# Four passes in one program: semaphores that count on through all passes, and the later query squares on ScalarE

### What does this kernel compute?

```
x = x + tanh(g0) * norm(x) * decayed_sum_over_time(ctx**2)        # layer 0, then experts
x = x + tanh(g) * attention(norm(x), ctx); x = x + tanh(g) * moe(norm(x))   # layers 1, 2
q = norm_head(latents @ Wq); k, v = split([ln(ctx), latents] @ Wkv)         # layer 3
z = softmax(q @ norm_head(k).T) @ v @ Wout + ...; z = z + attention(rms(z))
x = x + tanh(g7) * (rms_last of (z + top-2 of 8 gelu experts with a capacity))
```

### What does the change do?

Semaphores are made once, each with its number of increments per pass. Every wait adds the passes gone by (`due`), and the opening's waits count one pass further (`ahead`). The clears, the barriers and the copy of x fall away, all passes stand in one program block, the last norm of a pass is worked step by step in the next pass's ffn0, and the fourth pass opens no fifth. The squares of query tiles 1 to 3 go from GpSimd to ScalarE.

```diff
+        def due(sem, n):
+            return n + now["block"] * total[sem.num]
+        def ahead(sem, n):
+            return n + (now["block"] + 1) * total[sem.num]
...
                 # turn_pairs
-                pe.wait_ge(rows_ready, 2 * turn + pair + 1)
+                if turn == 0:
+                    pe.wait_ge(opened, due(opened, 1))
+                else:
+                    pe.wait_ge(rows_ready, due(rows_ready, 2 * turn + pair - 1))
...
                     # ffn0, tensor
-                    turn_pairs(pe, prev, turn_no, xn_next)
+                    turn_pairs(pe, None, turn_no, xn_next)
+                    pe.wait_ge(c_taken, due(c_taken, 2))
+                    pe.wait_ge(kv1.v_ready, due(kv1.v_ready, TILES))
+                    if prev is not None:
+                        pe.wait_ge(prev, 8 * i)
                     pe.wait_ge(l0_loaded, 16)
...
                     # ffn0, gpsimd
-                    pool.memset(h_shared[:, :, 352:384], 0.0).then_inc(rest_cleared, 1)
-                    pool.wait_ge(comb_ready, 1)
+                    pool.wait_ge(comb_ready, due(comb_ready, 1))
+                    pool.memset(h_shared[:, :, 352:384], 0.0)
...
+                        if (t, g) == (0, 1) and i > 0:
+                            give_root(pool, 4)
...
                     # ffn0, vector
-                    dve.sem_inc(rows_ready, 2)
-                    dve.wait_ge(stored, 16 * i + 16)
-                    link(dve.tensor_copy(x[:, :, :], x_next[:, :, :]))
...
+                    last_rows = iter(()) if i == 0 else rms_last(dve, link)
                     for s in range(n + 2):
                         if s < n:
                             gate_up(s)
+                            some(last_rows, 1)
                             some(next_rows, 3)
+                        if s == 6 and i > 0:
+                            dve.wait_ge(stored, 16 * i)
...
-                            dve.scalar_tensor_tensor(x[:, t, :], banks[6 + t % 2][:, 0:D], tg[:, 4:5], x[:, t, :],
+                            dve.scalar_tensor_tensor(x[:, t, :], banks[6 + t % 2][:, 0:D], tg[:, 4:5], x_next[:, t, :],
...
                 # perceiver, scalar
                     square_keys(1)
+                    square_queries(1)
                     for i in range(n + 1):
...
+                        if i in (0, 2):
+                            square_queries(i // 2 + 2)
...
+                    def square_queries(t):
+                        act.wait_ge(q_copied, due(q_copied, 2 * t + 2))
+                        act.wait_ge(q_summed, due(q_summed, t))
+                        act.activation(q_sq, q_rows[t % 2], ACT.Square).then_inc(q_squared, 2)
...
                 # perceiver, gpsimd
                     root_keys(1)
-                    square_queries(1)
                     scale_queries(1)
-                    square_queries(2)
                     root_keys(2)
                     scale_queries(2)
                     root_keys(3)
-                    square_queries(3)
...
                 # ffn3; more = i + 1 < BLOCKS
-                        if s == 2:
+                        if s == 2 and more:
                             turn_context(pe)
...
-                    next_block = open_rows(dve, link)
+                    next_block = open_rows(dve, link) if more else iter(())
...
-                    run(rms_last(dve, link))
+                    if not more:
+                        run(rms_last(dve, link))
...
-            clear(flow + opening + kv1.sems + kv2.sems + kv3.sems + [s for _, sems in stages for s in sems])
```

More of the change, by code:

```diff
@@ L54, with __init__ @@
 class Chain:
-    def __init__(self, sem):
-        self.engine, self.sem, self.n = None, sem, 0
+    def __init__(self, sem, n=0):
+        self.engine, self.sem, self.n = None, sem, n
     def on(self, engine):
@@ L210, in build, with wait_for @@
         eps_cache = {}
+        total = {}
+        now = dict(block=-1)
         def named(names):
             named.n += 1
-            return [holder[-1].enter_context(nc.semaphore(f"{n}_{named.n}")) for n in names.split()]
-        named.n = 0
-        holder = [ctx]
+            sems = []
+            for name in names.split():
+                name, _, per_block = name.partition(":")
+                sems.append(ctx.enter_context(nc.semaphore(f"{name}_{named.n}")))
+                total[sems[-1].num] = int(per_block or 0)
+            return sems
+        named.n = 0
+        def due(sem, n):
+            return n + now["block"] * total[sem.num]
+        def ahead(sem, n):
+            return n + (now["block"] + 1) * total[sem.num]
+        def wait_for(engine, signal):
+            sem, value = signal
+            engine.wait_ge(sem, due(sem, value))
         def stage(names, body):
-            sems = named(names)
+            if len(stages) == len(stage_sems):
+                stage_sems.append(named(names))
             parts = Parts()
-            body(parts, *sems)
-            stages.append((parts, sems))
+            body(parts, *stage_sems[len(stages)])
+            stages.append(parts)
+        stage_sems = []
         stages = []
-        flow = named("rows_ready rows_turned rowsT_ready dve_steps variance_ready root_ready")
+        flow = named("rows_ready:16 rows_turned:16 rowsT_ready:16 dve_steps variance_ready root_ready")
         rows_ready, rows_turned, rowsT_ready, steps_sem, variance_ready, root_ready = flow
@@ L391, in build, with __init__ @@
         class KeysValues:
[L394 to L397, removed]
+            def __init__(self, w, src, k_bias, count, key_parts):
+                self.w, self.src, self.k_bias, self.count = w, src, k_bias, count
+                self.k_done, self.v_done, self.k_ready, self.v_ready, self.kx_ready = named(
+                    f"k_done:{key_parts} v_done:2 k_ready:{key_parts} v_ready:4 kx_ready:4")
             def keys(self, pe, bank):
@@ L407, in take_keys_of_pair @@
                 own = slice(2 * P * pair, 2 * P * pair + 2 * P)
-                act.wait_ge(self.k_done, pair + 1)
+                act.wait_ge(self.k_done, self.count(self.k_done, pair + 1))
                 act.activation(kT[:, own], bank[:, own], ACT.Identity, bias=self.k_bias).then_inc(self.k_ready, 1)
@@ L420, in take_keys @@
             def take_keys(self, act, bank):
-                act.wait_ge(self.k_done, 1)
+                act.wait_ge(self.k_done, self.count(self.k_done, 1))
                 act.activation(kT, bank[:, :], ACT.Identity,
@@ L425, in place_values @@
             def place_values(self, dve, t, bank):
-                dve.wait_ge(self.v_done, t // 2 + 1)
+                dve.wait_ge(self.v_done, self.count(self.v_done, t // 2 + 1))
                 at = (t % 2) * 256
@@ L589, in take_pT @@
                         if t >= 2:
-                            act.wait_ge(mixed, t - 1)
+                            act.wait_ge(mixed, due(mixed, t - 1))
                         for half in range(2):
-                            act.wait_ge(turned, 2 * t + half + 1)
+                            act.wait_ge(turned, due(turned, 2 * t + half + 1))
                             act.copy(pT[t % 2][:, 512 * half:512 * half + 512],
@@ L643, in _ @@
                         if 0 <= step - 3 < TILES:
-                            dve.wait_ge(done, step - 2)
+                            dve.wait_ge(done, due(done, step - 2))
                             finish(dve, link, step - 3, o_bank(step - 3)[:, 2 * P:2 * P + D]).then_inc(taken, 1)
                         if step in (4, 6):
-                            dve.wait_ge(taken, step - 2)
+                            dve.wait_ge(taken, due(taken, step - 2))
                             next_rows = after(dve, link, (step - 4) // 2)
@@ L652, in attention @@
             ends = []
-            stage("q_done q_ready scored s_ready p_ready turned pT_ready mixed oT_ready done taken", body)
+            stage("q_done:2 q_ready:2 scored:4 s_ready:8 p_ready:8 turned:8 pT_ready:8 mixed:4 oT_ready:4 done:4 taken:4", body)
             return ends[0]
@@ L704, in sum_over_time @@
         def sum_over_time(pe):
-            pe.wait_ge(squared, 1)
+            pe.wait_ge(squared, ahead(squared, 1))
             for t in range(TILES):
@@ L873, in take_T @@
                     def take_T(s):
-                        act.wait_ge(turned, s + 1)
+                        act.wait_ge(turned, due(turned, s + 1))
                         if s >= 2:
-                            act.wait_ge(down_done, s - 1)
+                            act.wait_ge(down_done, due(down_done, s - 1))
                         n = 384 if steps[s][1] == 4 else 256
@@ L954, in body @@
                 ends.append(Ends((hid_ready, len(steps) - 1), (taken, 4)))
-            stage("cleared routed halves sig comb up sil weighted hid turned hidT down taken", body)
+            stage("routed:1 halves:1 sig:1 comb:1 up:20 sil:20 weighted:16 hid:20 turned:20 hidT:20 down:20 "
```

(116 more changed lines are left out.)

432 lines of the change are left out of this document (198 added, 234 removed).

### Where does the old version spend its time?

One profiled execution on the slowest core, in us unless ns is written; L12 is line 12 of the kernel. 1 busy time (PEld: TensorE's weight loads), 2 busy tenths in 40 slices (PEclk: granted clock), 3 DMA queues, 4 the chain that ended last, 5 costly groups with the idle time before them and its releaser, 6 DMA issues. The chain is left out here.

```text
span 1692.3 us, 28855 instructions
## 1 busy us (share of the span) xinstructions
PE 1421.5 (84%) x11038; PEld 930.3 (55%) x11038; DVE 1087.9 (64%) x3306; ACT 736.3 (44%) x1397; POOL 410.0 (24%) x318
## 2 busy tenths in 40 slices
PE   5788988897877988798878898879887799888977
PEld 4455744564654664366555564446555467445645
DVE  3456765777636676686754676667664667657776
ACT  0254434663334533565424543456432444345632
POOL 1121310630031230261013031055012223116300
PEclk8799999998989999999989999999898999999989
DMA  9000000000000000000000000000000000000000
GB/s 337 0 1 1 1 1 1 1 2 16 1 7 1 1 1 1 1 2 17 1 7 1 1 1 1 1 1 2 16 1 8 1 1 1 1 0 2 2 16 7
DMA packets 16824, 19.60 MB, mean 12 GB/s; under 512 B 3352, under 2 KB 15400, under 8 KB 16172
## 3 DMA queue, kind: packets, MB, share of 16 engines
q1 hardware_dynamic: 16688, 17.75, 3.1%
HBM read 16.70 MB, written 1.05 MB: 10 GB/s over the span
## 5 line engine op out<-in xcount | busy, mean ns | idle before, releaser
L251 POOL TENSOR_TENSOR root<-variance,minus_half 128x2 f32<-128x2 f32 (+1 forms) x75 | 58.2, 776 | 734.1 <-DVE variance L268 460.7
L1068 ACT ACTIVATE work<-bank,w_f 128x512 f32<-128x512 f32 x128 | 88.0, 687 | 118.4 <-PE bank L1005 118.1
L1016 PEld LDWEIGHTS bank<-w_f1d,work 128*128 128x128 f32 x1024 | 119.4, 192 | 15.3 <-issue 15.3
L1571 ACT ACTIVATE work<-work,small 128x128 f32<-128x128 f32 x256 | 78.3, 388 | 96.5 <-DVE small L1703 96.5
L1005 PE MATMUL bank<-xnT,w_f 128*128 128x512 f32 x256 | 119.8, 615 | 0.0
L1016 PE MATMUL bank<-w_f1d,work 128*128 128x129 f32 x1024 | 119.5, 275 | 0.0
L1626 POOL TENSOR_TENSOR small<-small 128x16 f32<-128x16 f32 x32 | 92.9, 2904 | 84.7 <-DVE small L1662 83.1
L1661 DVE TENSOR_REDUCE small<-work 128x16 f32<-128x1024 f32 x48 | 58.5, 1218 | 54.3 <-ACT work L1540 42.9
L1402 PE MATMUL bank<-w_x,cxT 128*128 128x512 f32 x128 | 66.5, 643 | 32.0 <-DVE work L1675 27.1
L1097 POOL TENSOR_TENSOR small<-small,minus_half 128x4 f32<-128x4 f32 x32 | 57.6, 1799 | 139.5 <-DVE small L1136 139.5
L620 DVE TENSOR_REDUCE small<-bank 128x8 f32<-128x512 f32 x96 | 65.6, 683 | 34.6 <-PE bank L487 34.6
(11 more groups left out here) (289 smaller groups left out, 3319.2 us busy)
## 6 DMA issues: line engine op xcount, KB each, us to landing
w_f<-in_f_dram SPq DMA_DIRECT2D x1, 2616.0 KB
w_f<-in_f_dram SPq DMA_DIRECT2D x1, 2180.0 KB, 26.6
w_x<-in_x_dram SPq DMA_DIRECT2D x1, 2115.0 KB
w_l<-in_l_dram SPq DMA_DIRECT2D x1, 2088.5 KB, 21.3
w_f1d<-in_f1d_dram SPq DMA_DIRECT2D x4, 512.0 KB
work<-in_x_dram SPq DMA_DIRECT2D x5, 256.0 KB, 2.8
work<-in_ctx_dram SPq DMA_DIRECT2D x5, 256.0 KB, 3.3
out_dram<-x SPq DMA_DIRECT2D x4, 256.0 KB, 2.3
```

The costliest lines, as they stand in the source:

```text
L1016: pe.matmul(z_of(e, t)[:, 0:129], hT[e % 2][:, c, t * P:(t + 1) * P], w_f1d[:, c, e, :], start=(c == 0), stop=(c == 3))
L1068: act.activation(hT[e % 2][:, c, :], banks[n % 3][:, :], ACT.Relu, bias=k_f1["b1"][:, n:n + 1]).then_inc(hT_ready, 1)
L1571: ins = act.activation(s_sb[b % 2][:, c * P:(c + 1) * P], s_sb[b % 2][:, c * P:(c + 1) * P], ACT.Exp, bias=negmax[b % 2][:, c:c + 1])
```

### How long did it take before?

| what | before |
|---|---|
| time, median of 3 | 1697.77 us (1696.64 to 1699.97) |
| the profiled execution's own time | 1694.08 us |
| its span in the profile | 1692.3 us |
| TensorE matmul busy | 1421.5 us (84%) |
| VectorE busy | 1087.9 us (64%) |
| ScalarE busy | 736.3 us (44%) |
| GpSimd busy | 410.0 us (24%) |
| mean granted TensorE clock | 0.939 of full speed |

### What happened to the run time?

The edit saved 2.3% of the run time.

The kernel after takes 1657.03 us, the median of 4 runs (1656.22 to 1657.67), beside 1697.2 us (1692.7 to 1699.97, 4 runs) for the kernel before. The ratio is 0.9766 with a 95% interval of 0.9744 to 0.9787, so 36 to 43 us are gone. The two profiled spans are 1692.3 and 1655.4 us: 36.9 us to be found.

What follows compares the result with a forecast made beforehand. TensorE was taken as busiest (84% of the span), but a VectorE chain as all that runs at the joins, where most of the change acts. Savings of 21 + 5 + 1 + 9.6 = 36.6 us gave 1661 us, range 1650 to 1674.

Steps and rivals of the forecast that it cites:

- three joins: Between passes: router matmuls start once the last sums are done and turned pairs evacuated; some 7 us a join, 21 us.
- last pass without opening: Last pass: no next pass is prepared, so context pieces and two sets of four transposes leave TensorE's chain; about 5 us.
- end of the preparation: After the preparation: the barrier and clears there may give 1 us.
- squares on ScalarE: Latent attention: nearly all of VectorE's 2.42 us wait for GpSimd's square of the second query tile goes; about 9.6 us in four passes.
- the charge of 1 us: Next pass's gates: cost per join of the norm's four steps moved between VectorE's gate products, its root into GpSimd's queue.
- The way to the other side: Next pass: held GpSimd and VectorE slow gate steps, squares delay ScalarE's exponentials, costing more than saved; 1703 us, slower 0.02.

### Why was the prediction right?

The forecast was 1661 us (1650 to 1674), and 1657.03 us came. It was a sum of four terms. By the traces they measured:

| term | forecast | measured | from |
|---|---|---|---|
| three joins | 21 us | 18.6 us | end of the last sums to the start of GpSimd's fourth key blocks, late in the next pass's gates |
| last pass without opening | 5 us | 4.6 us | last ffn3, 46.20 to 41.57 us |
| end of the preparation | 1 us | 1.2 us | first evacuation, at 62.17 us before and 60.95 after |
| squares on ScalarE | 9.6 us | 16.6 us | first iteration of the loop in four perceivers, first maximum to second |
| all other stretches | none | 4.1 us lost | rest to the spans' 36.9 us |

**Main cause.** The kernel is faster because two waits are gone. At each of three joins the next pass's router no longer waits for the last norm and for the barriers and clears behind it: it starts 0.21 us after the last sums instead of 8.21, and 18.6 us went at the three joins. In each of four passes VectorE no longer waits 2.4 us for GpSimd's square, and TensorE's slow matmuls behind that wait are gone too, 16.6 us in all. With the norm back at the end of the pass and TensorE waiting for the store's landing, the router started 8.32 us after the sums again and the kernel took 1674.17 us; with the squares back on GpSimd it took 1669.27 us.

**The joins** were right in their mechanism. The forecast said that the router would start 7.9 us sooner and that the norm moved into the next pass's gates would cost 1 us. It starts 8.0 us sooner, and the router itself is 0.8 us shorter, at a granted clock of 1.00 where it was 0.50. Of what the forecast put into this wait, the store's landing and the copy of x were not in TensorE's way: at the third join before, its transposes began at 1285.36 us, right behind the barriers and clears, and the copy, which did wait for the landing, at 1285.56. The joins gave 2.4 us less than forecast because from the router's copy to the fourth key blocks the gates take 39.5 us instead of 36.9 (mean of three joins before). The norm is the smaller part: between traces with as many slow matmuls it makes 0.2 to 0.9 us, so the charge of 1 us was fair. The larger part is half clock, which the forecast left out: after a wait of 3.9 us for the routing, two pairs of 512-column matmuls take 1.92 us each where they take 1.02 at full clock. With the norm back at the end of the pass the joins took 1.2 to 2.4 us more, so deferring it still pays. The way to the other side, a held GpSimd and VectorE and delayed exponentials, came to no more than that: with the squares on ScalarE the loop's first iteration shrank and the rest kept its 58.6 us.

**The last pass** was right: TensorE set the end of that stage, and 4.6 us of its work went. With the opening put back the stage took 46.17 us.

**The end of the preparation** came out near its 1 us, but the traces don't set it apart from their spread: the first evacuation came at 62.2 to 64.4 us in the three traced kernels with barriers and at 61.0 to 62.5 us in the five without.

**The squares** are the term that was mis-sized. The forecast said that nearly all of VectorE's 2.42 us of idle time goes, 9.6 us in four passes. 16.6 us went: 4.2 in each. The missing part stood in the same iteration of the trace before: while VectorE waited, TensorE sat idle for 4.32 us, and then ran the next keys in 2.93 us (1.99 after) and the next transposes in 2.68 us (1.91 after), 1.7 us at half clock that came and went with the wait. With this part of the change alone the kernel took 1679.83 us, 10 to 20 us less than before, and that iteration was as short as in the kernel after.

**What the forecast left out** is that half clock then appears at other places. From the fourth key blocks to the perceiver's first maximum, passes 2 to 4 took 203.3, 202.6 and 203.4 us before and take 205.0, 205.2 and 205.2 us: 6.1 us lost. The first keys of the perceiver, 1.96 us in every pass before and 3.57 to 3.60 us in these three, are 4.9 us of it; the other stretches won 1.9 us. Why the clock is lower just there stays open. The four terms sum to 41.0 us, and with the 4.1 us lost elsewhere 36.9 us of span went. That the forecast's sum, 36.6 us, came so near is luck: the squares gave 7.0 us more than it said, the joins 2.4 us less, and half clock elsewhere took most of the rest.

### What carries over to other kernels?

Where stages meet, read from the trace the time from the last result that the next stage needs to the first instruction that uses it; what stands between (a norm, a barrier, a store's landing) can run inside the next stage or fall away if its inputs stay alive. Look for waits that stand there side by side: here two barriers with clears, and a store and its landing, each took 2.3 to 2.5 us behind the norm, and with the landing awaited and the barriers gone the router was as late as before. Charge the moved work to the stage that takes it: here 0.2 to 0.9 us of norm came back in each gate stage, and more than that as half clock behind a longer wait of TensorE. When an engine's wait leaves TensorE idle, count the slow matmuls after the gap with the wait: here 2.4 us of wait were worth 4.2.

### What did the runs show of the hardware?

The same instructions ran at different TensorE clocks. The first keys of the perceiver took 1.96 us in one pass and 3.57 us in the next, after 1.20 us of idle time in both. A perceiver with 852 matmuls took 96.75, 98.11 or 99.84 us in passes of one run (the one with the norm at the end), at mean granted clocks of 1.00, 0.98 and 0.97, and whole runs of one kernel lay 14 us apart (the one that kept the fifth opening). The Trainium skill, "TensorE: Matmul & The Clock Gate", Part 1, says that the count of slow matmuls varies from run to run of one kernel. Each kernel here has one trace, so the traces show this only between the passes of one run, where it agrees. Changes of a few microseconds must therefore be read from a stretch between two events, not from the total.

A VectorE operation can be held by GpSimd. The last step of the norm (L340, 128x512) takes 0.75 us alone and 1.93 us in all three passes where it began while GpSimd's key product of 1.90 us was running; in the third it began at 1269.28 us, the product ended at 1270.66, and it ended at 1271.21. The Trainium skill, "SBUF — State Buffer", section "Who interferes with whom", says that a VectorE operation with two SBUF inputs contends with a GpSimd operation that reads SBUF; this case agrees for the key product. It does not hold for GpSimd's root of few elements: in all four passes the addition of the bias to x, 128x512 with two inputs, took 0.68 us with a root of 128x16 (2.90 us) running beside it; the like addition that makes x_next takes 0.69 us.
